# Attention scores as plain f32 products in row groups of 32, with Q and K copied from PSUM

**Profile.** How to read it: one execution, slowest core, us unless ns; L and a number is a source line. 1 busy time by engine, 2 the same in 40 slices (tenths; PEclk the granted TensorE clock), 3 DMA queues, 4 the chain that set the end, 5 groups by cost and what they waited for, 6 DMA issues and landing times. The chain is left out here.

```text
span 822.5 us, 13385 instructions
## 1 busy us (share of the span) xinstructions
PE 690.9 (84%) x4702; PEld 492.1 (60%) x4702; DVE 481.8 (59%) x1261; ACT 282.8 (34%) x467; POOL 183.3 (22%) x205
## 2 busy tenths in 40 slices
PE   5862469998999999899998999999899797699990
PEld 4750356565666656566665656666565555598870
DVE  2996335738366473846738465563846634577774
ACT  2110114233242423325243241524324041476661
POOL 0000531111220111122011220201211000467754
PEclk9995659999999999999999999999999978799996
DMA  2390842251522325042240605233040503622200
GB/s 90 103 322 11 290 69 60 60 95 36 90 53 52 72 48 109 23 90 53 53 98 22 129 2 90 54 66 65 2 90 2 91 15 128 214 64 93 95 25 10
DMA packets 56775, 64.50 MB, mean 78 GB/s; under 512 B 7390, under 2 KB 50115, under 8 KB 56456
## 3 DMA queue, kind: packets, MB, share of 16 engines
q1 hardware_dynamic: 43256, 44.92, 22.8%
q10 hardware_dynamic: 10512, 10.62, 5.8%
q0 software_dynamic: 2944, 8.13, 3.1%
HBM read 29.56 MB, written 9.31 MB: 47 GB/s over the span
## 5 line engine op out<-in xcount | busy, mean ns | idle before, releaser
L1362 DVE TENSOR_REDUCE a_nmax<-wide 128x4 f32<-128x1024 f32 x128 | 150.4, 1213 | 42.6 <-PE wide L982 41.9
L856 POOL TENSOR_TENSOR a_rstd<-a_var,nhalf 128x2 f32<-128x2 f32 x40 | 27.9, 696 | 468.4 <-DVE a_var L1327 468.4
L1213 ACT ACTIVATE a_E<-wide 128x1024 f32<-128x1024 f32 x128 | 124.4, 1019 | 22.8 <-PE wide L982 22.3
L1186 ACT ACTIVATE a_th<-bank 128x512 f32<-128x512 f32 x48 | 28.6, 597 | 197.8 <-PE bank L921 197.8
L133 PE MATMUL bank<-a_th,dw 128*128 128x256 f32 x320 | 86.7, 408 | 3.7 <-ACT a_th L1186 3.5
L133 PE MATMUL bank<-dw,a_th 128*128 128x256 f32 x320 | 82.2, 388 | 0.0
L982 PE MATMUL wide<-a_K,a_Q 48*128 48x256 f32 x512 | 63.9, 333 | 18.1 <-DVE a_nmax L1362 8.5
L133 PEld LDWEIGHTS bank<-a_th,dw 128*128 128x128 f32 x320 | 58.4, 196 | 22.9 <-ACT a_th L1186 9.7
L133 PEld LDWEIGHTS bank<-dw,a_th 128*128 128x128 f32 x320 | 57.2, 190 | 22.0 <-ACT a_th L1186 10.5
L982 PE MATMUL wide<-a_Q,a_K 50*128 50x256 f32 x512 | 61.0, 328 | 11.1 <-ACT a_E L1213 7.7
L971 PE MATMUL bank<-a_E,a_va 128*32 128x256 f32 x1024 | 69.4, 389 | 0.9 <-ACT a_E L1213 0.9
(11 more groups left out here) (274 smaller groups left out, 1146.5 us busy)
## 6 DMA issues: line engine op xcount, KB each, us to landing
a_K<-a_stage SPq DMA_DIRECT2D x64, 128.0 KB, 3.6
a_Q<-a_stage SPq DMA_DIRECT2D x64, 128.0 KB, 4.7
w<-in_w_dram SPq DMA_DIRECT2D x1, 4096.0 KB
a_K<-a_stage ACTq DMA_DIRECT2D x32, 128.0 KB, 3.0
a_Q<-a_stage ACTq DMA_DIRECT2D x32, 128.0 KB, 4.4
xc_d<-a_x SPq DMA_DIRECT2D x16, 256.0 KB, 4.2
m_w<-in_w_dram SPq DMA_DIRECT2D x8, 512.0 KB, 7.3
dw<-in_wall_dram SPq DMA_DIRECT2D x9, 256.0 KB, 4.6
```

What stands on the lines that cost most here:

```text
L856: pool.tensor_tensor(rstd[l][:, :], var[l][:, :], nhalf[:, 0:T], ALU.pow).then_inc(rs_ok[l].s, 1)
L1186: act.activation(halves(dst[l]), pT[l][:, :], ACT.Copy).then_inc(done[l].s, 1)
L1213: act.activation(Ex[g % 2][:, kt, :, :], pW[r % 2][:, :].rearrange("p (h s) -> p h s", h=4), ACT.Exp, scale=HD ** -0.5).then_inc(ex.s, 1)
L1362: dve.tensor_reduce(nmax[l][:, t, :].rearrange("p (h c q e) -> p h q c e", h=HALVES, c=C, q=2)[:, jj // 2, jj % 2, :, :], pW[r % 2][:, :]. ...
```

**Old kernel.**

| what | value |
|---|---|
| time of the profiled execution; its span | 824.36 us; 822.5 us |
| TensorE matmul (PE) busy | 690.9 us (84%), 4702 records |
| VectorE (DVE) busy | 481.8 us (59%) |
| ScalarE (ACT) busy | 282.8 us (34%) |
| GpSimd (POOL) busy | 183.3 us (22%) |
| scores, line 982, 512 + 512 records | 63.9 + 61.0 us |
| `fill` products into banks, line 931, 208 records | 36.2 us |
| maxima, line 1362, 128 instructions | 150.4 us, 1213 ns each |
| exponentials, line 1213, 128 instructions | 124.4 us, 1019 ns each |
| low parts, line 1313, 64 instructions | 24.0 us |

**Task.**

```python
q, k, v = (heads(q), heads(k), heads(v))            # (B, 16, 256, 16)
scores = jnp.einsum('bhqd,bhkd->bhqk', q, k) / jnp.sqrt(jnp.asarray(hd, x.dtype))
attn = jax.nn.softmax(scores, axis=-1)
o = jnp.einsum('bhqk,bhkd->bhqd', attn, v)
```

**Patch.**

- The weights of Q and K are spread on the chip, once, in the gate stage by GpSimd: each head's 16 features are padded to 32 output rows, so K and Q need two 256-column weight blocks each (`W_K`, `W_K2`, ...), and a projection gives four heads in row groups of 32.
- ScalarE copies each projection from PSUM to `K` and `Q` directly, with the bias (and the row of ones for the maxima) added as the activation's bias; there is no split, no `stage` tile, no stacking DMA, no bias product.
- Scores are plain f32 products over 16 rows (17 with the maxima). The maxima are one f32 row for each head; their low part is gone.
- The idle products at the start and in the third round go, those of the second half and of the tail change in number. The projections' places among the rounds move a little; which work stands at the seam, and in which order, stays.

```diff
-QK_ROWS = 3 * HD
-QKM_ROWS = QK_ROWS + 2
+QK_ROWS = HD
+QKM_ROWS = QK_ROWS + 1
-FILL_TAIL = ((3, 2), (2, 3))
-FILL_START = ((1, 3), (0, 3))
-FILL_FIRST = ((5, 3), (3, 5))
-FILL_SECOND = {1: 1, 2: 1, 3: 3}
+FILL_TAIL, FILL_AO = 3, 4
+FILL_SECOND = ({1: 1, 2: 1, 3: 3}, {3: 3})
-        Q, K = both("Q", [P, HC, S], F32R), both("K", [P, HC, S], F32R)
-        stage = both("stage", [P, 2, C, 2, S], F32R)
+        Q, K = both("Q", [P, SLOTS, S]), both("K", [P, SLOTS, S])
...
+            def heads(l, w, bank, done):
+                for m in range(2):
+                    last = by_feature(l, w, bank, m)
+                last.then_inc(done[l].s, 1)
...
-                        part_ = slice(64 * c, 64 * c + rows)
-                        s = 2 * jj + e
+                        part_ = group(2 * (jj % 2) + c, rows)
+                        s = 2 * (jj // 2) + e
                         last = pe.matmul(pW[r % 2][:, c * 512 + e * S:c * 512 + (e + 1) * S], left[l][part_, s, tok(t)],
                                          right[l][part_, s, :], start=True, stop=True)
...
-                warm(pW[0], 1)
-                fill(pW[0], FILL_START[l][a])
-                for c in range(C):
-                    pe.wait_ge(k_r[c][l].s, k_r[c][l].at(i, a))
-                    pe.wait_ge(q_r[c][l].s, q_r[c][l].at(i, a))
                 for r in range(ROUNDS):
+                    if r % (ROUNDS // HALVES) == 0:
+                        h = r // (ROUNDS // HALVES)
+                        pe.wait_ge(kh_ok[l].s, kh_ok[l].at(i, 2 * a + h))
+                        pe.wait_ge(qh_ok[l].s, qh_ok[l].at(i, 2 * a + h))
...
-                    if r == 2:
-                        fill(pT[l], FILL_FIRST[l][a])
...
                 elif n == 18:
-                    bias(2, pD[l])
                     pe.wait_ge(hi_x4[l].s, hi_x4[l].at(i, 0))
-                    by_feature(l, W_KB, pD[l], 0, False)
+                    heads(l, W_KB, pD[l], mm_k)
                 elif n == 19:
-                    by_feature(l, W_KB, pD[l], 1, False).then_inc(mm_k[l].s, 1)
+                    heads(l, W_KB2, pT[l], mm_k)
...
-            def heads_hi(i, l, x_, bank, mm, r, a, done, tile, hi_rows):
-                act.wait_ge(mm[l].s, mm[l].at(i, a))
-                for c in range(C):
-                    act.wait_ge(r[c][l].s, r[c][l].at(i, a - 1))
-                act.activation(stage[l][:, x_, :, 0, :], bank[l][:, :].rearrange("p (c s) -> p c s", c=C), ACT.Copy
-                               ).then_inc(done[l].s, 1)
...
+            def half_of(tile, l, h):
+                return tile[l][:, 2 * h:2 * h + 2, :].rearrange("p a b -> p (a b)")
+            def heads_biased(tile, l, h, bank, col, done):
+                for m in range(2):
+                    last = act.activation(tile[l][:, 2 * h + m, :], bank[:, m * S:(m + 1) * S], ACT.Identity,
+                                          bias=hb[:, col + 2 * h + m:col + 2 * h + m + 1])
+                last.then_inc(done[l].s, 1)
```

More of the change, by code:

```diff
@@ L31 @@
 HC = H // C
+HBIAS = 11
 G, EPG = 4, 2
@@ L43 @@
 UNITS = (H // 2) * T
-W_PROJ, W_K, W_V, W_Q, W_O, W_1, W_2, W_QB, W_KB, W_VB, W_OB = range(11)
+W_PROJ, W_K, W_K2, W_V, W_Q, W_Q2, W_O, W_1, W_2, W_KB, W_KB2, W_QB, W_QB2, W_VB, W_OB = range(15)
 WEIGHTS = W_OB + 1
-DW_LOADS = WEIGHTS + 2 * (2 * C - 1)
-ORDER = (W_K, W_V, W_PROJ, W_Q, W_O, W_1, W_2, W_KB, W_QB, W_VB, W_OB)
+WALL = {W_V: 2, W_PROJ: 0, W_O: 4, W_1: 5, W_2: 6, W_VB: 9, W_OB: 10}
+SPREAD = ((W_K, 1), (W_Q, 3), (W_KB, 8), (W_QB, 7))
+DW_LOADS = len(WALL) + 2 * (2 * C - 1)
+SLOTS, GROUP = 4, 32
 MM = ALU.mult
@@ L204, in gate_stage @@
         w_in, small_in, w_hi, w_lo, mask0, masks = sems("w_in small_in w_hi w_lo mask0 masks")
-        dw_in, ahead_in, chunk_in = sems("dw_in ahead_in chunk_in")
-        chunk = ctx.enter_context(nc.sbuf_tensor("g_chunk", [2 * C, C * S], F32))
+        dw_in, ahead_in, dw_zero, hb_zero, spread_ok = sems("dw_in ahead_in dw_zero hb_zero spread_ok")
+        raw_in = [sem(f"g_raw_in{j}") for j in range(len(SPREAD))]
         lane = lambda n: [sem(f"g_{n}{l}") for l in range(2)]
@@ L235, in _ @@
             sp.dma_start(gw["w1"][:, :, :], I["g_w1"].rearrange("(c p) n -> p c n", p=P)).then_inc(small_in, 16)
-            for n in ORDER:
+            for j, (_, at) in enumerate(SPREAD):
+                sp.dma_start(raw[:, j, :, :], I["wall"][at].rearrange("(c p) n -> p c n", p=P)).then_inc(raw_in[j], 16)
+            for n, at in WALL.items():
                 if n not in (W_O, W_OB):
-                    sp.dma_start(dw[:, n, :, :], I["wall"][n].rearrange("(c p) n -> p c n", p=P)).then_inc(dw_in, 16)
+                    sp.dma_start(dw[:, n, :, :], I["wall"][at].rearrange("(c p) n -> p c n", p=P)).then_inc(dw_in, 16)
                     continue
@@ L253, in _ @@
                          ).then_inc(ahead_in, 16)
-            sp.dma_start(ahead["bfeat"][:, :, :], I["bfeat"]).then_inc(ahead_in, 16)
-            sp.dma_start(chunk[:, :], I["chunk"]).then_inc(chunk_in, 16)
-            sp.dma_start(ahead["part"][:, :], I["part"]).then_inc(ahead_in, 16)
+            sp.wait_ge(hb_zero, 1)
+            for x_, col in ((2, 1), (1, 5)):
+                for q in range(2):
+                    for c in range(C):
+                        r0 = GROUP * (2 * q + c)
+                        for h in range(2):
+                            sp.dma_start(ahead["hb"][r0:r0 + HD, col + 2 * h:col + 2 * h + 2],
+                                         I["bfeat"][c, x_, :].rearrange("(k h q e) -> h q k e", h=2, q=2, e=2)[h, q]
+                                         ).then_inc(ahead_in, 16)
+            for m in range(C):
+                sp.dma_start(ahead["hb"][:, 9 + m:10 + m], I["bfeat"][m, 0, :].rearrange("(p o) -> p o", o=1)
+                             ).then_inc(ahead_in, 16)
             sp.dma_start(ahead["brow"][:, :], I["br"].partition_broadcast(P)).then_inc(ahead_in, 16)
             sp.dma_start(ahead["wr"][:, :, :], I["wr"].rearrange("(c p) n -> p c n", p=P)).then_inc(ahead_in, 16)
-            sp.wait_ge(ahead_in, 16 * 10)
+            sp.wait_ge(ahead_in, 16 * 26)
+            sp.wait_ge(spread_ok, 4 * len(SPREAD))
             sp.wait_ge(dw_in, 16 * DW_LOADS)
@@ L287, in _ @@
                                    pattern=[[CH4, B]], channel_multiplier=-1).then_inc(masks, 1)
+            pool.memset(ahead["hb"][:, :], 0.0).then_inc(hb_zero, 1)
+            last = None
+            for n, _ in SPREAD:
+                last = pool.memset(dw[:, n:n + 2, :, :], 0.0)
+            last.then_inc(dw_zero, 1)
+            pool.wait_ge(dw_zero, 1)
+            for j, (n, _) in enumerate(SPREAD):
+                pool.wait_ge(raw_in[j], 16)
+                for ic in range(C):
+                    for c in range(C):
+                        heads = dw[:, n:n + 2, ic, :].rearrange("p h (e q c k) -> p h e q c k", e=2, q=2, c=C)
+                        pool.tensor_copy(heads[:, :, :, :, c, 0:HD].rearrange("p h e q k -> p h e q k"),
+                                         raw[:, j, ic, c * P:(c + 1) * P].rearrange("p (k h q e) -> p h e q k", h=2, q=2, e=2)
+                                         ).then_inc(spread_ok, 1)
             pool.wait_ge(var_ok, 1)
@@ L572 @@
     "tail": {},
[L573 removed]
+    "middle": {1: 0, 7: 2, 10: 7.25, 17: 14.95, 20: 16.45, 21: 16.5, 23: 16.6, 24: 16.95},
     "last": {1: 0, 7: 7.5},
[L575 removed]
+    "first": {1: 1, 3: 4, 4: 4.75, 5: 6.25, 11: 15.45, 14: 16.95, 15: 16.96},
 }
 AT_DVE = {
[L578 removed]
+    "own": {2: 15.45, 3: 15.7, 4: 16.95, 5: 5.5},
     "tail": {1: 0, 3: 0},
[L580 removed]
+    "middle": {4: 0, 5: 0.25, 13: 12.2, 14: 14.45, 15: 16.2},
     "last": {4: 1.75, 5: 4.75, 9: 16.7},
[L582 removed]
+    "first": {8: 11.5, 9: 12.25},
 }
@@ L627, in both @@
             return [sb(f"{name}{l}", shape, dt) for l in range(2)]
-        cin, x, pos, rows, brow, bfeat, chunk_r, part, wr = (
-            ahead[n] for n in "cin x pos rows brow bfeat chunk_r part wr".split())
-        bsplit = sb("bsplit", [2 * C, 3, P], F32R)
-        Q, K = both("Q", [P, HC, S], F32R), both("K", [P, HC, S], F32R)
-        stage = both("stage", [P, 2, C, 2, S], F32R)
+        cin, x, pos, rows, brow, hb, wr = (ahead[n] for n in "cin x pos rows brow hb wr".split())
+        Q, K = both("Q", [P, SLOTS, S]), both("K", [P, SLOTS, S])
         Ex = both("E", [P, T, 4, S])
@@ L653, in lanes @@
             return [lane(name, n) for name in names.split()]
-        ones_ok, w1_in, bias_ok = (one(n) for n in "ones_ok w1_in bias_ok".split())
+        ones_ok, w1_in, hb_ok = (one(n) for n in "ones_ok w1_in hb_ok".split())
         cin_in, x_in, vT_in = lane("cin_in", 1, 16), lane("x_in", 1, 16), lane("vT_in", 1, 16)
-        q_r, k_r = ([lane(f"{n}{c}", 2, 48) for c in range(C)] for n in ("q_r", "k_r"))
-        max_r = [lane(f"max_r{h}", 2, 64) for h in range(HALVES)]
+        max_r = [lane(f"max_r{h}", 2, 16) for h in range(HALVES)]
```

(174 more changed lines are left out.)

91 lines of the change are left out of this document (31 added, 60 removed).

**After the run.** Change in run time: +25.9%.

The kernel became 26% slower: 1043.26 us (median of four runs, 1032.71 to 1050.21) against 825.72 us on the same chip; the ratio is 1.259, 95% interval 1.249 to 1.269. The profiled execution took 1032.71 us, its span is 1031.0 us.

A forecast was written before the change was run, and what follows sets the result against it. The prediction took TensorE to bound the attention stage: 7.5 (score rounds) + 3.8 (projections) - 2 (removed work) - 2.5 (idle refilled) = about 6.8 us an attention, 109 us in 16, so 934 us, range 885 to 985.

The forecast's parts named there:

- the two terms of added work: Attention stage: longer score rounds, +7.5 us an attention, and doubled Q and K projection products, +3.8 us an attention.
- the savings: Attention stage: about 2 us an attention from removed fills and bias products, about 2.5 us from idle time filled again.
- second record of each score product: Score rounds: four two-record f32 products replace four one-record fp32r products, +0.47 us in 16 rounds, +7.5 us an attention.
- doubled Q and K projections: Projections: padding to 32 rows a head needs eight f32 products instead of four in each input, +3.8 us an attention.
- what was taken away, and idle time filled: Attention stage: removed fills and bias products, about 2 us, and idle time or drains refilled, about 2.5 us an attention.
- At full granted clock ... added TensorE work shows almost one for one.: Steady attention stretches: TensorE is busy 34.73 and 35.41 of 37 us, so added TensorE work lengthens the time nearly equally.
- A score round grows from 0.43 to about 0.9 us, since products on two row groups run two at a time.: Score rounds: four f32 products on two row groups overlap in pairs, adding 0.47 us a round, 7.5 us an attention.
- Four more f32 pairs of projection products cost 3.8 us an attention.: Q and K projections: four more pairs at 0.96 us each, +3.8 us an attention.
- About 2 us for removed idle products and biases, and 2.5 us of idle time filled again, an attention.: Attention stage: the two savings subtracted from 7.5 + 3.8 us, leaving about 6.8 us an attention.
- The strongest way to the other side: seams set the period, 795 us.: Attention seams: without copy, subtraction and stack transfer each attention starts 2 us earlier, about 795 us; chance of faster 0.07.
- the other warning: Score rounds: if the row groups did not overlap, the time would exceed 1,050 us; no separate chance given.
- The forecast terms: Attention stage: 7.5 + 3.8 - 2 - 2.5, about 6.8 us an attention, 109 us in 16.

**Why the prediction was wrong.**

It said slower, 934 us in a range of 885 to 985 us; 1043.26 us was measured. The direction was right, and the two terms of added work were near. The clock was left out, and the savings were put too high.

The kernel became slower because TensorE, which was already busy for 551 of the 615 us of the attention stage, was given more records: at full clock (the length of the stage times its mean granted clock) the stage grew from 591 to 724 us, by 133 us. And the granted clock of that stage then fell from 0.96 to 0.88, which cost the other 84 us (217.5 - 133). The 217.5 us come apart so, the added work and the clock each measured by runs that differ in one thing:

| part | forecast | measured | by |
|---|---|---|---|
| second record of each score product | 120 us | 127 and 128 us | stage at full clock, plain f32 against fp32r: 727 - 600 over 32 rows, 724 - 596 over 16 and 17 rows |
| doubled Q and K projections | 61 us | 46 and 54 us | stage at full clock, whole against halved projections: 727 - 681 over 32 rows, 724 - 670 over 16 and 17 rows |
| what was taken away, and idle time filled | -72 us | -40 to -49 us | what is left of 133 us, not measured alone |
| fall of the clock | 0 | 84 us | times, scores over 16 and 17 rows against 32 rows: 1042.16 - 957.74 (68.7 us by the medians of all executions) |

- **"At full granted clock ... added TensorE work shows almost one for one."** This is the step that failed. The windows of the kernel before show 1.00 in the steady stretches, and the sum took that for a constant. The change replaced score products over 48 and 50 rows by products over 16 and 17 rows that last more than twice as long, and in their rounds the clock fell to the lower of its two levels (1.2 of 2.4 GHz), with TensorE busy 4.00 of 4 us. With the same products widened to 32 rows, zeros in the added ones, the clock of the stage was 0.95 and the time 957.74 to 974.85 us, inside the range that was forecast. The removed idle products had a share in the fall: with them put back beside the thin products the clock was 0.92, and their own work took the gain. The Trainium skill, "TensorE: Matmul & The Clock Gate", section "HAM oscillation — how this bites in real kernels", puts the falls of the clock in a matmul kernel down to waits of TensorE for its data. Here TensorE waits for as long over 16 and 17 rows as over 32 (busy 522.52 and 521.58 of 540 us), the clock falls twelve times in the one and once in the other, and four of the twelve falls have no wait in the 6 us before; so waits alone do not explain them, and the measurement decides.
- **A score round grows from 0.43 to about 0.9 us, since products on two row groups run two at a time.** Right. Rounds hand over after 0.85 (16 records in 1.70 us) to 1.06 us, and taking the second record away saved 127 us at full clock where 0.47 us x 256 rounds made 120. The Trainium skill, "TensorE: Matmul & The Clock Gate", section "Part 3: Packing small matmuls — row/col tiling", has matmuls on distinct row groups run at the same time; the trace agrees, eight records on two row groups hold TensorE for 1.06 us and four records on the full array for 0.96 us.
- **Four more f32 pairs of projection products cost 3.8 us an attention.** Near, but too high: 46 to 54 us in 16 attentions, 2.9 to 3.4 us each; when they are halved with 32 score rows, TensorE's idle time in the stage goes from 43 to 50 us, so a part of their work had stood in place of waits. In the time it could be seen only with the clock held up. Halving the projections in the kernel after, by itself, took 54 us of work from the stage and won no time (1057.15 us), since the clock went to 0.81.
- **About 2 us for removed idle products and biases, and 2.5 us of idle time filled again, an attention.** Too much: 40 to 49 us are left for both in 16 attentions, 2.5 to 3.1 us each instead of 4.5. The idle products were worth about 24 us at full clock, by the kernel with them put back. TensorE's idle time in the stage went from 64 to 43 us, 1.3 us an attention instead of 2.5, and it is 43 us with the clock held up by 32 rows as well. The wait for the stacks, 2.1 us in 400 us, did vanish, and there was little more to win.
- **The strongest way to the other side: seams set the period, 795 us.** It did not happen. With copy, subtraction and transfer gone, no seam shortened the stage; and the other warning, above 1,050 us if row groups did not overlap, was not the reason either, though the time came near.

The forecast terms make 109 us, and 133 us were measured at full clock: that alone would have given about 958 us, inside the range. The 84 us of the clock carried the time out of it. What stays open is why products over 16 and 17 rows lower the clock, how much of the last 40 to 49 us the bias products make, and why the clock at one record over 32 rows is 0.93 and not the 0.96 of the kernel before.

**What to carry to other kernels.**

Where TensorE is the bound, price its records first: work taken from VectorE and the queues (29 us of VectorE, half of the packets) bought at most the 21 us by which TensorE's idle time fell, and plain f32 for fp32r doubled the records of every score. Then ask whether the new mix of products keeps the clock: a product over 16 rows takes as long as one over 32 (the stage at full clock lasts 724 and 727 us), and here padding to 32 with zeros gave 69 to 84 us for no added record. When an experiment takes TensorE work away and the time stands still, read the granted clock before calling that work free, and repeat it with the clock held up.

**What the runs showed of the hardware.**

- The granted clock can fall while TensorE is busy without a break: near 290 us of the kernel after it fell with TensorE busy for all of the 8 us before. With equal records, columns and order, products over 16 and 17 rows had a stage clock of 0.88 and over 32 rows 0.95, although the added rows only multiply zeros on one side or both.
- The clock can take back a saving in full: 256 records fewer, 54 us of work less at full clock, clock 0.88 to 0.81, no time won.
- One kernel's runs differ by this: the repeats of the kernel after spread over 1.7% (1032.71 us at a mean clock of 0.879 to 1050.21 us at 0.863), those of the kernel before over 0.3% (824.42 to 826.97 us).
- Added work can be paid back by the clock: idle products put back added 24 us of work, the clock went from 0.88 to 0.92, and no cost in time could be shown.
